# Decoder layer on one core: both layer norms done per tile inside the first stage, another order of the last batch

### What does this kernel compute?

```python
x = x + attn(layernorm(x))                                # 256 x 2 layout over [L=16, N=128, E=256], causal over L, 16 heads of 16
x = x + xattn(layernorm(x), ctx_2048, mask, mask)         # 16 batches, 16 heads of 8, 128 channels x 256 columns
x = x + ffn(layernorm(x))                                 # int32 weights less 128, times a scale; silu(gate) * up, down; 704 hidden
```

### What was edited?

The input is loaded by tile in a ring of six and normed tile by tile in the first stage: the moments on VectorE, the power and the scaling on GpSimd, the turn on TensorE, the copy on ScalarE. VectorE adds the residual to each output and takes its moments; the sum is placed in `x_all` and the two moments in `ln2` by a small DMA. GpSimd's preparation of masks and weights is spread over the iterations. Of the second stage, the query and key projections of batch 1 and the value projections of all batches move to earlier slots, and so do the context loads. For the last batch the output is stored in two parts, both reciprocals come first, and the product, sum and third moments are VectorE's. Products whose result nobody reads (`fill_in`, `keep_busy`) are added or moved.

```diff
+X_RING = 6
-LN2_GROUPS = ((0, 1), (1, 4), (4, 8), (8, 12), (12, 16))
+def q_due(slot, offset):
+    n = due(slot, offset)
+    if n == 1:
+        return None
+    return 1 if slot - offset == 3 else n
+def k_due(slot, offset):
...
+    return 1 if slot - offset == 7 else n
@@ sync
-            for quarter in range(4):
-                l4 = slice(4 * quarter, 4 * quarter + 4)
-                sp.dma_start(x_all[:, l4, :], x_pos[:, l4, :]).then_inc(sem(f"x_loaded{quarter}"), 16)
+            def x_tiles(n):
+                r = n % X_RING
+                sp.dma_start(x_tile[r][:], x_pos[N8 * n:N8 * n + N8, :, :]).then_inc(sem(f"x_loaded{r}"), 16)
+            x_tiles(0)
...
                 if y:
                     n, r = number(y), y[1]
+                    if n:
+                        ln2_placed(n - 1)
                     sp.wait_ge(sem("y1_ready"), n + 1)
-                    sp.dma_start(y_all[N8 * n:N8 * n + N8, :, :], y1[r][:]).then_inc(sem(f"y_placed{r}"), 16)
+                    sp.dma_start(x_all[N8 * n:N8 * n + N8, :, :], y1[r][:]).then_inc(sem(f"y_placed{r}"), 16)
+                    if n + X_RING < TILES:
+                        x_tiles(n + X_RING)
...
+            def ln2_placed(n):
+                sp.wait_ge(sem("rstd2_set"), n + 1)
+                sp.dma_start(ln2[N8 * n:N8 * n + N8, :, :], mv2[:, n, :]).then_inc(sem("ln2_placed"), 16)
...
+                n = due(t, 16)
+                if n == L - 1:
+                    r = n % RING
+                    sp.wait_ge(sem("o2_first_set"), n + 1)
+                    sp.dma_start(o_dram[n, 0:4:2].rearrange("hb p t -> p hb t"), o2[r][:, 0:4:2, :]
+                                 ).then_inc(sem("o_last_stored"), 16)
...
-                n = due(t, -22)
+                n = due(t, -30)
                 if n is not None and n >= RING:
                     inputs(n)
@@ tensor
+                def normed():
+                    n = number(c)
+                    pe.wait_ge(sem("xn1_set"), n + 1)
...
+                    for h in range(EH):
+                        last = nc.tensor.transpose(bank[0][:, h * P:(h + 1) * P], xn1[c[1]][:, h * P:(h + 1) * P], ident[:])
+                    last.then_inc(sem("xt_full"), 1)
...
                 if b:
                     turn(2)
+                if c:
+                    normed()
                 if a:
                     scores()
...
+            def fill_in(products):
+                for _ in range(products):
+                    mm(bank[5][:, 0:E], ident[:], w_up[:, 0, 0:E], start=True, stop=True)
@@ down
+                if n == L - 2 and third == 2:
+                    pe.wait_ge(sem("prob2_ready"), 16 * L)
+                    fill_in(6)
@@ due(t, 26)
+                    if n == L - 1:
+                        fill_in(2)
@@
-                n = due(t, 1)
+                n = due(t, -7)
...
                     last.then_inc(sem("v_full"), 1)
@@ scalar
+                if b:
...
+                    nc.scalar.copy(prob1_t[2].rearrange("p h t -> p (h t)"), bank[TURN_BANKS[2]][:]).then_inc(sem("pt1_third_set"), 1)
+                if c:
...
+                    nc.scalar.copy(xt[c[1]][:].rearrange("p h t -> p (h t)"), bank[0][:, 0:E]).then_inc(sem("xt_set"), 1)
@@ vector
+                def summed():
...
+                    v.tensor_tensor(y1[yr][:], bank[1][:, E:2 * E], x_tile[yn % X_RING][:], ALU.add).then_inc(sem("y1_ready"), 1)
...
-            def added(i):
...
-                if t == -14:
+                if t == -13:
                     for r in range(RING):
                         dve.wait_ge(sem(f"y_placed{r}"), 16 * len(range(r, TILES, RING)))
-                    added(0)
...
+                    dve.wait_ge(sem("ln2_placed"), 16 * TILES)
+                    for q in range(2):
+                        v.tensor_scalar(xn2[q][:], x_all[:, q, :], ln2[:, q, 0:1], ln2[:, q, 1:2], ALU.subtract, ALU.mult
+                                        ).then_inc(sem("xn2_set"), 1)
...
                 if n is not None:
                     half_reciprocal(n, 0)
+                    if n == L - 1:
+                        half_reciprocal(n, 1)
+                        dve.wait_ge(sem("rec2_set"), 2 * L)
+                        dve.wait_ge(sem("num_masked"), L)
+                        v.tensor_tensor(att2[:], num[n % RING][:], rec2[:], ALU.mult).then_inc(sem("att2_set"), 1)
+                        dve.wait_ge(sem("att2_set"), L)
+                        dve.wait_ge(sem("res_ready"), n - RING + 1)
+                        v.tensor_tensor(x2[n % RING][:], x_all[:, n, :], att2[:], ALU.add).then_inc(sem("x2_set"), 1)
+                        ln3(n)
@@ gpsimd
+            def ln1(n):
+                pool.wait_ge(sem("var1_set"), n + 1)
+                g.tensor_tensor(mv1[:, n, 1:2], mv1[:, n, 1:2], minus_half[:, 0:1], ALU.pow).then_inc(sem("rstd1_set"), 1)
+                if n:
...
+                    g.tensor_scalar(xn1[n % RING][:], x_tile[n % X_RING][:], mv1[:, n, 0:1], mv1[:, n, 1:2],
+                                    ALU.subtract, ALU.mult).then_inc(sem("xn1_set"), 1)
...
+            def stage1(at):
+                c, _, _, y = at
+                n = number(c) if c else None
+                if n == 1:
+                    mask_parts()
...
+                if n and n + 1 < TILES:
+                    ln1(n + 1)
```

More of the change, by code:

```diff
@@ L225, in _ @@
                 sp.dma_start(dst, src).then_inc(sem("w1_loaded"), 16)
+            for n in range(2, X_RING):
+                x_tiles(n)
             mask_flat = mask.rearrange("b o t -> (b o) t")
@@ L353, in keep_busy @@
                     mm(bank[7][:, 0:width], pad[:, 0:P], pad[:, 0:width], start=True, stop=True)
+            pe.wait_ge(sem("ident_loaded"), 16)
             pe.wait_ge(sem("consts_set"), 1)
[L356 to L375, removed]
-            def stage1(at):
-                _, a, b, y = at
+            def stage1(at):
+                c, a, b, y = at
+                def normed():
+                    n = number(c)
+                    pe.wait_ge(sem("xn1_set"), n + 1)
+                    if b:
+                        pe.wait_ge(sem("pt1_set"), 3 * number(b) + 2)
+                    elif a:
+                        pe.wait_ge(sem("kw1_set"), number(a) + 1)
+                        pe.wait_ge(sem("q1_set"), number(a) + 1)
+                    for h in range(EH):
+                        last = nc.tensor.transpose(bank[0][:, h * P:(h + 1) * P], xn1[c[1]][:, h * P:(h + 1) * P], ident[:])
+                    last.then_inc(sem("xt_full"), 1)
                 def scores():
@@ L444, in stage1 @@
                     for h in range(EH):
-                        last = mm(bank[1][:, 0:E], xt[:, h, n].rearrange("p n l -> p (n l)"), w_qkv[:, h, 2 * E:3 * E],
+                        last = mm(bank[1][:, 0:E], xt[a[1]][:, h, :], w_qkv[:, h, 2 * E:3 * E],
                                   start=h == 0, stop=h == EH - 1)
@@ L603, in stage2 @@
                     elif n >= 2:
-                        pe.wait_ge(sem("vt_set"), n - 1)
+                        pe.wait_ge(sem("vt_set"), n)
                     else:
-                        pe.wait_ge(sem("kf_set"), n + 1)
-                    last = mm(bank[6][:, 0:E], wq2[:], xn2[n % RING][:], start=True, stop=True)
-                m = due(t, -20)
+                        pe.wait_ge(sem("kf_set"), 2)
+                        at_least(pe, sem("qf_set"), n)
+                    mm(bank[6][:, 0:E], wq2[:], xn2[n % RING][:], start=True, stop=True).then_inc(sem("q_full"), 1)
+                m = k_due(t, -20)
                 if m is not None:
                     pe.wait_ge(sem(f"c_loaded{m % RING}"), 16 * (m // RING + 1))
[L611 to L614, removed]
+                    if m == 1:
+                        pe.wait_ge(sem("kf_set"), 1)
+                    elif m == 2:
+                        pe.wait_ge(sem("vt_set"), 1)
+                    mm(bank[6][:, E:2 * E], wk2[:], c_in[m % RING][:], start=True, stop=True).then_inc(sem("k_full"), 1)
+                if t == -20:
+                    keep_busy(1, 512)
+                elif m == 1:
+                    keep_busy(3, 512)
+                elif n in (0, 1):
                     keep_busy(4, 512)
-                elif n == 0:
-                    keep_busy(8, 512)
                 n = due(t, 28)
@@ L684, in exps @@
                     for h in range(4):
+                        if h == 2 and g == 1 and a:
+                            q_copied()
                         head = 8 * (h // 2) + 2 * g + h % 2
@@ L698, in stage1 @@
                 if b:
-                    for g in range(1, 4):
+                    for g in range(4):
                         exps(g)
-                if y:
-                    yn, yr = number(y), y[1]
-                    act.wait_ge(sem("y1_full"), yn + 1)
-                if a:
+                elif a:
+                    q_copied()
+                if b:
+                    bn = number(b)
```

(149 more changed lines are left out.)

234 lines of the change are left out of this document (106 added, 128 removed).

### Where does the old version spend its time?

How to read it: one execution, slowest core, us unless ns; L and a number is a source line. 1 busy time by engine, 2 the same in 40 slices (tenths; PEclk the granted TensorE clock), 3 DMA queues, 4 the chain that set the end, 5 groups by cost and what they waited for, 6 DMA issues and landing times.

```text
span 563.2 us, 12826 instructions
## 1 busy us (share of the span) xinstructions
PE 503.8 (89%) x4783; PEld 343.3 (61%) x4783; DVE 405.0 (72%) x700; ACT 342.9 (61%) x1042; POOL 179.6 (32%) x232
## 2 busy tenths in 40 slices
PE   6899999999876557789999999999999999999967
PEld 3668878878643323336666666666656666665556
DVE  7578778778738546668887887878789788775332
ACT  3578788788841214766676676676667666556511
POOL 3799500000005423333442452352353343021110
PEclk9999999999998666959999999999999999999998
DMA  8651000000303354545646646645745663421120
GB/s 252 223 120 52 20 13 20 20 11 22 76 20 96 73 150 113 143 124 149 174 116 152 185 109 162 180 123 135 187 130 138 168 174 96 100 77 54 34 66 19
DMA packets 66669, 60.18 MB, mean 107 GB/s; under 512 B 5872, under 2 KB 60976, under 8 KB 66608
## 3 DMA queue, kind: packets, MB, share of 16 engines
q1 hardware_dynamic: 65872, 57.27, 38.7%
q0 software_dynamic: 736, 2.10, 1.6%
HBM read 31.83 MB, written 25.17 MB: 101 GB/s over the span
## 4 chain that ended last, share of the span: by engine, by line
PE 42%; DMA 17%; ACT 16%; issue 8%; DVE 8%; POOL 4%; SPq 4%; POOLq 0%; DVEq 0%; ACTq 0%
ACT small L686 11%; PE bank L491 9%; DMA o_dram<-ints 7%; PE bank L482 6%; PE bank L504 5%; PE score L434 5%; DMA small<-o_dram 4%; PE score L520 3%; PE bank L544 3%; DMA rows<-in_ctx 3%; ACT wide L757 2%; PE bank L409 1%; POOL small L1139 1%; ACT small L793 1%; POOL small L1118 1%
## 5 line engine op out<-in xcount | busy, mean ns | idle before, releaser
L757 ACT ACTIVATE wide<-bank 128x512 f32<-128x512 f32 x256 | 139.1, 597 | 58.5 <-PE bank L544 57.4
L978 DVE TENSOR_REDUCE nmax<-score 128x4 f32<-128x1024 f32 x128 | 154.5, 1216 | 12.6 <-PE score L520 11.7
L482 PE MATMUL bank<-wide,va 128*16 128x256 f32 x1024 | 67.5, 394 | 4.3 <-issue 1.2
L544 PE MATMUL bank<-qs,turned 56*128 56x256 bf16 x512 | 54.1, 279 | 4.3 <-ACT wide L757 3.2
L491 PE MATMUL bank<-small,w_gate 128*128 128x128 f32 x352 | 51.2, 289 | 5.2 <-DVE mid L928 3.0
L520 PE MATMUL score<-turned,qs 56*128 56x256 bf16 x512 | 53.6, 291 | 0.0
L491 PEld LDWEIGHTS bank<-small,w_gate 128*128 128x128 f32 x352 | 43.6, 194 | 15.6 <-ACT small L746 6.8
L925 DVE SCALAR_TENSOR_TENSOR small<-small,bank 128x256 f32<-128x256 f32 x44 | 18.1, 412 | 43.8 <-ACT small L726 43.5
L504 PE MATMUL bank<-w_down,mid 128*128 128x256 f32 x168 | 46.3, 398 | 3.4 <-DVE mid L928 3.3
L491 PE MATMUL bank<-small,w_up 128*128 128x128 f32 x352 | 48.4, 281 | 0.0
L1118 POOL TENSOR_TENSOR small<-small 128x256 f32<-128x256 f32 x16 | 10.7, 670 | 116.8 <-ACT small L793 116.7
(11 more groups left out here) (141 smaller groups left out, 988.7 us busy)
## 6 DMA issues: line engine op xcount, KB each, us to landing
o_dram<-ints SPq DMA_DIRECT2D x16, 512.0 KB, 5.4
turned<-k_dram SPq DMA_DIRECT2D x32, 224.0 KB
qs<-q_dram SPq DMA_DIRECT2D x32, 224.0 KB
k_dram<-small SPq DMA_DIRECT2D x16, 384.0 KB, 3.7
q_dram<-small SPq DMA_DIRECT2D x16, 384.0 KB, 3.4
small<-o_dram SPq DMA_DIRECT2D x32, 128.0 KB, 2.7
x_all<-in_x SPq DMA_DIRECT2D x4, 512.0 KB, 5.6
wide<-small SPq DMA_DIRECT2D x16, 128.0 KB
```

What stands on the lines that cost most here:

```text
L482: last = mm(bank[6][32 * g:32 * g + 2 * DH2, s * E:(s + 1) * E], va[n % RING][:, kt, 8 * s + 4 * quad + g, :], prob2[quad][:, g, s, kt * E ...
L544: last = mm(bank[4 + s][:, kt * E:(kt + 1) * E], ks[r][rows, k, kt * P:(kt + 1) * P], qs[r][rows, k, :], start=True, stop=True)
L757: nc.scalar.activation(prob2[quad][:, k % 4, s, :], bank[4 + s][:], ACT.Exp).then_inc(sem("prob2_ready"), 1)
L978: v.tensor_reduce(nmax2[r].rearrange("p (s k a) -> p k s a", s=2, k=SLOTS)[:, k], score[k % 2].rearrange("p s (a t) -> p s a t", a=2), AX_ ...
```

### How long did it take before?

| what | value |
|---|---|
| median of 3 runs | 570.44 us |
| profiled execution, time / span | 565.04 / 563.2 us |
| TensorE matmul busy | 503.8 us, 89% |
| VectorE, ScalarE, GpSimd busy | 405.0, 342.9, 179.6 us |
| granted TensorE clock, mean | 0.952 |
| one load of a quarter of `x` | 4.09 us |
| period of the first stage (one tile) | 8.5 us |
| period of the second stage (one batch) | about 20.2 us |

### What happened to the run time?

Run time went down by 1.1%.

The kernel after took 560.86 us, median of 4 runs (557.77 to 561.99), against 568.86 us before over 4 runs (the 570.44 us are the median of three of these): a ratio of 0.9889, with an interval of 0.9851 to 0.9928. It is faster by 1.1%, some 8 us in the medians, where 23 were forecast, and outside the range of 536 to 558 us. The two profiled executions have spans of 563.2 and 559.5 us, 3.7 us apart; the table divides those spans at events that both traces have. A period is the time from one tile's scores to the next tile's.

What follows compares the result with a forecast made beforehand. TensorE was taken to limit the first stage and most of the time from 256 us, wait chains the rest; 5.5 - 3 + 10 + 6 + 5 = 23.5 us off 570.44 gave 547 us, 8 in 10 between 536 and 558.

Steps and rivals of the forecast that it cites:

- The other engines have 1.6 us free: First stage: the other engines' idle time takes a new norm, residual and copy; 0.2 us per tile, 3 us in all, charged.
- Keys and queries no longer wait for each other and the exponentials run on: First stage: keys and queries are freed, exponentials continue under the product; part of the reason for charging only 0.2 us per tile.
- TensorE is the limit: First stage: TensorE is busy 8.41 us of every 8.5 us and so bounds it; turns add about 0.45 us per tile.
- The way to the other side: First stage: fuller order stretches each tile by 1.8 us, 29 us go, time 576 us; slower by over 1% given 0.02.
- The start: Kernel start: first query-key product needs one tile's norm, begins near 10 us instead of 20.5; 5.5 us saved.
- The stall behind GpSimd's mask work: Start: GpSimd prepares the mask ahead of the third tile's norm and waits for late loads, so only 5.5 us counted.
- The seam between the stages: Between stages: second norm's moments come beside the placement, 26 us falls to near 17, 10 us; earlier context loads, 6 us.
- The end: Last batch's store and layers: 1.7, 1.8 and 1.5 us saved, taken as 5 us in the sum.
- The store in two parts: End: half of the last store (4.78 us) goes early, saving 1.7 us.
- the filled waits: Last layers: filled waits bring 3.37 us for 16 products back towards 2.07, saving 1.5 us.
- The reciprocals, product and sum on VectorE: End, last batch: doing these on VectorE saves 1.8 us.

### Why was the prediction wrong?

The main cause: the period of the first stage, from one tile's scores to the next tile's, became 1.69 us longer (8.50 to 10.19 us, 21.9 us over 13 tiles), where 0.2 us a tile, 3 us in all, had been charged. Between the two profiled executions (563.2 and 559.5 us) all other stretches together gave 25.6 us, and this left 3.7 of them. Two edits make the loop together. ScalarE's copy of the queries was made to wait for VectorE's masked keys, and 1.45 us of new work (sum, moments, mean, variance) was put on VectorE ahead of those keys. So ten of the 16 exponentials of each tile wait for all that stands ahead of the keys in VectorE's queue, and the next scores wait for the exponentials. With that one wait turned round, and all else as in the changed kernel, it took 540.3 us instead of 560.9, with a period of 8.94 us. With the wait kept and the new work moved behind the keys it took 546.5 us, with a period of 9.23. Either edit undone takes most of the 1.69 us away; 0.44 us stay with the first.

Point by point:

- **"The other engines have 1.6 us free" was the step that failed.** It read the idle time of a period on VectorE and ScalarE as room for new work, and so charged 0.2 us per tile. VectorE had 1.7 us idle per tile before and 2.8 after, and still 0.7 us more of moments per tile lengthened a period by 0.70 us and the kernel by 8.4. Idle time in a queue that runs in order is no room, if the work goes in at a place where others wait for what stands behind it.
- **"Keys and queries no longer wait for each other and the exponentials run on" was the second.** The diff does put the copy of the queries in the midst of the exponentials, so six of 16 run ahead. But it also turns the wait between queries and keys round, and I read that as both being set free. The trace has ScalarE standing 2.1 us at that copy in every tile looked at.
- **"TensorE is the limit" missed the loop.** It was busy 8.41 of 8.50 us, and the changed kernel gives it the turns of the input as well. But in the changed kernel it stood idle 1.3 us of each 10.19. With the wait turned round it did the same work in 8.94 and was nearly full again (8.69 of 8.95 us). Its busy time had risen by 0.28 us a tile, and the period by 0.44, where the forecast counted 0.45 us for the turns and charged 0.2 in all. The Trainium skill, Perfetto Trace Analysis, section Identifying the Most-Contended Engine, says that matmul busy time is no good measure of how near TensorE is to its peak, as matmuls are pipelined, and judges by the share of peak arithmetic and by the weight loads. The rows bear that out: with the wait turned round the matmuls were busy 97% of two periods and the weight loads 78%, and still 0.7 us more of VectorE's work lengthened a period by 0.63 us.
- **The way to the other side was named with about the right size and too small a chance.** I wrote that 1.8 us more per tile would cost 29 us and end at 576. A period took 1.69 us more, over 13 periods, and the gains beside it stayed. No wait or queue was named for it, so the size was a guess. To all outcomes but faster by over 1% I gave 0.05; the kernel was faster by 1.1%, the way that was forecast, because the gains elsewhere happened to outweigh the loop.
- **The start** (one tile's norm ahead of the first product, and no longer sixteen; 5.5 us forecast) gave 4.0. The first product of queries and keys began at 8.0 us, where 10 had been said and 20.5 was measured before, and the first tile's scores came 10.5 us sooner (13.41 against 23.86). By the third tile's scores 6.5 of these were lost. The stall behind GpSimd's mask work, which I had named, is 3.8 of them: with that work moved behind the norm those scores came 3.7 us sooner.
- **The seam between the stages**, 16 us forecast, gave 14.1: 8.1 from the last output product to the first scores and 6.0 to the first gate product, where the waits for context loads are gone. I had counted on the clock for a part. It did not rise: 0.68 in the changed kernel's front of the second stage and 0.70 before. The sum was loose as well: the 26 us it started from count from the start of the last placement (165.16 us) and not from its end (169.40), and 26 less 17 is 9 and not 10.
- **The end** (the last batch's store and layers), 5 us forecast, gave 3.7. The store in two parts gave 2.1 (1.7 forecast). The last layers gave 1.7 (1.5 forecast for the filled waits): their first 16 products took 2.05 us at a granted clock of 1.00 (2.4 GHz) instead of 3.37 us at 0.59 as a mean; ahead of them TensorE had been busy 4.59 of 4.71 us instead of 0.58 of 3.86. No run left the fillers out. The reciprocals, product and sum on VectorE gave nothing for 1.8: they brought the last norm 1.4 us closer to the load (4.69 us behind it instead of 6.12), but it was ready at 546.29 us and its turn started at 547.85, behind a product of the batch before, whose input had been held back in VectorE's queue by just that work, and behind the fillers.
- **Not forecast**: 3.4 us less over the middle of the second stage, from its first gate product to the last store. TensorE stood idle 2.6 us less there (7.7 us instead of 10.2). Which edit did it was not tested.

### What carries over to other kernels?

When work is added to an engine inside a pipelined loop, don't compare it with the engine's idle time; write down what stands behind it in that engine's queue, who waits for that, and follow it round to the same instruction of the next iteration. A wait whose direction is turned in a diff is a change of its own, and deserves a sum of its own: turning it back took 20.5 us off, more than any other part. Where such a loop is suspected, turn the wait round, and read the period and not only the total time. More work on the suspected engine shows that the engine is in the loop, but here it cost 0.70 us a tile with the wait and 0.63 without it; the ways through the engine were told apart by turning the wait and by moving the work.

### What did the runs show that I had not expected?

- With the queries' wait turned round, 0.7 us more of VectorE's work per tile still cost 0.63 us per tile, 8.2 us in the 13 periods and 12.7 us in all. Undoing a loop left another way through the same queue, 1.25 us shorter.
- The front of the second stage, from its first scores to its first gate product, took 58.8 us in the changed kernel and between 55.5 us (only the wait turned round) and 61.0 us (the wait turned round and VectorE's new work behind the keys) in its variants, though nothing of that stage was changed. It goes with the granted clock: for the same 357 or 358 products TensorE was busy 45.1 us at a mean clock of 0.76 in the first, 48.9 us at 0.68 in the changed kernel and 51.4 us at 0.65 in the last. What sets the clock there was not tested. So differences of a few us in the total time of these kernels do not measure the first stage; its period does. 3.5 us won ahead of this stretch by moving GpSimd's mask work were gone by the end of the kernel, 2.3 of them as longer TensorE time in this stretch.
